# A new order of slots, paired weighted sums and a rearranged beginning in a fused GCN, attention and layer-norm kernel

## The diff under test

The pieces of a step get other slots on all engines. The weighted sums are made two at a time, in every fourth slot, with six units in the ring of `pt` and three tiles instead of four in the ring of row scores. The halves of the GCN product and the groups of queries and keys use the two banks in another order, and the stack of keys of the second group is loaded one step later in the queue. At the beginning the GCN weight and its bias have a semaphore of their own, the product waits for the first remainder alone, and GpSimd adds the bias of the first graph before it splits the other weights. Two rows of ones per stack, before written by GpSimd, are loaded from a small tile. The mask of the row scores is made six slots later, that of the column scores keeps its slot. TensorE gets 5 matmuls after the transposes of the adjacency and 9 behind the first GCN product whose results nobody reads.

```diff
@@ -45,9 +45,10 @@
     TILES = G * QUAD
     UNITS = TILES // 2
     ST_BANKS = 3
-    MS_RING, PT_RING = 4, 4
+    MS_RING, PT_RING = 3, 6
     LN1_STEPS, LN2_STEPS = 12, 32
     LOADS = 3 * 16
+    WARM = 5, 9
...
@@ -239,11 +241,16 @@
                 sp.dma_start(adj_raw[:, tiles, :], adj.rearrange("(t p) m -> p t m", p=P)[:, tiles, :]).then_inc(adj_loaded[h], 16)
             sp.dma_start(x_raw[:, :, :], x_v[0][:, 0:2, :]).then_inc(x_loaded, 16)
             sp.dma_start(o[:, 2:4, :], x_v[0][:, 2:4, :]).then_inc(x_late, 16)
-            sp.dma_start(wg_raw, w_gcn.rearrange("(c p) d -> p c d", p=P)).then_inc(w_loaded, 16)
+            sp.dma_start(wg_raw, w_gcn.rearrange("(c p) d -> p c d", p=P)).then_inc(g_loaded, 16)
+            sp.dma_start(bias_g[:, :], b_gcn.partition_broadcast(P)).then_inc(g_loaded, 16)
             sp.dma_start(wp_raw, w_proj.rearrange("(c p) d -> p c d", p=P)).then_inc(w_loaded, 16)
             sp.dma_start(wq_raw, w_qkv.rearrange("(c p) d -> p c d", p=P)).then_inc(w_loaded, 16)
-            for tile, row in ((bias_g, b_gcn), (bias_p, b_proj), (gamma, ln_gamma), (beta, ln_beta)):
+            for tile, row in ((bias_p, b_proj), (gamma, ln_gamma), (beta, ln_beta)):
                 sp.dma_start(tile[:, :], row.partition_broadcast(P)).then_inc(w_loaded, 16)
+            sp.wait_ge(ones_made, 1)
+            for n in range(4):
+                row = k_stack[n // 2][KS + n % 2:KS + n % 2 + 1, :, :].rearrange("o h n -> o (h n)")
+                sp.dma_start(row.rearrange("o (a b) -> o a b", b=N // 8).bitcast(f32), ones[:, :]).then_inc(ones_loaded, 16)
 
...
@@ -284,20 +291,21 @@
                     sp.dma_start(out_v[index(b)], o[:, :, :]).then_inc(stored, 16)
 
             def step(i):
-                if not first_step(i):
-                    load_x(minus(i, -2), 0)
+                if i != 0:
+                    load_stack(i, 1, 1)
                 if i == 0:
                     load_stack(0, 1, 0)
-                    load_stack(0, 1, 1)
                 load_c(minus(i, 1), 1)
                 if not first_step(i):
                     load_x(minus(i, -2), 1)
+                if i == 0:
+                    load_stack(0, 1, 1)
                 load_stack(minus(i, -1), 0, 0)
                 load_stack(minus(i, -1), 0, 1)
                 load_c(i, 0)
+                load_x(minus(i, -3), 0)
                 if not filling(i):
                     load_stack(minus(i, -1), 1, 0)
-                    load_stack(minus(i, -1), 1, 1)
                 store(minus(i, 2))
 
             run(sp, step)
@@ -322,7 +330,13 @@
                         last = nc.tensor.transpose(ps[:, m, t * P:(t + 1) * P], adj_raw[:, t, m * P:(m + 1) * P], ident[:, :])
                     if h == 1:
                         last.then_inc(adj_t_made, 1)
-            pe.wait_ge(ones_made, 2)
+
+            def keep_warm(count):
+
+                for _ in range(count):
+                    nc.tensor.matmul(ps[:, AV, 0:2 * P], adj_raw[:, 0, 0:P], adj_raw[:, 0, 0:2 * P], start=True, stop=True)
+
+            keep_warm(WARM[0])
 
             def aggregate(b, c, half):
 
...
@@ -346,11 +360,11 @@
                 if live(b):
                     h, n = t // 2, t % 2
                     if n == 0:
-                        pe.wait_ge(w_lo_set, len(weights))
+                        pe.wait_ge(w_lo_set, 1)
                         pe.wait_ge(z_lo_set, upto(C, b, C))
-                        if b != 1:
-                            wait(pe, qk_lo_set, upto(2 * G, minus(b, 1), h + 3))
-                    rows, dst = slice(t * P, (t + 1) * P), ps[:, misc_bank(h), n * D:(n + 1) * D]
+                        if h == 1 and b != 1:
+                            wait(pe, qk_lo_set, upto(2 * G, minus(b, 1), 3))
+                    rows, dst = slice(t * P, (t + 1) * P), ps[:, misc_bank(1 - h), n * D:(n + 1) * D]
                     last = split_sum(dst, [((z_hi[:, c, rows], z_lo[:, c, rows]), (wg_hi[:, c, :], wg_lo[:, c, :]))
                                            for c in range(C)])
                     if n == 1:
...
@@ -360,11 +374,9 @@
                 if live(b):
                     if b == 1:
                         pe.wait_ge(qk_lo_set, upto(2 * G, 0, 2 * G))
-                    if c == 1:
-                        wait(pe, v_set, upto(2, minus(b, 1), 2))
-                        pe.wait_ge(y_set, upto(T, b, T))
-                    else:
-                        wait(pe, o_set, upto(2, minus(b, 3), 1))
+                    wait(pe, v_set, upto(2, minus(b, 1), c + 1))
+                    wait(pe, o_set, upto(2, minus(b, 3), c + 1))
+                    pe.wait_ge(y_set, upto(T, b, T))
                     for t in range(T):
                         last = nc.tensor.transpose(ps[:, misc_bank(c), t * P:(t + 1) * P],
                                                    y[:, parity(b), t, c * P:(c + 1) * P], ident[:, :])
...
@@ -374,14 +386,15 @@
 
                 if live(b):
                     if g == 0 and which == 0:
+                        pe.wait_ge(w_lo_set, len(weights))
                         pe.wait_ge(yt_lo_set, upto(C, b, C))
                     if g and b == 0:
                         pe.wait_ge(v_set, which + 1)
                     elif g:
                         pe.wait_ge(qk_lo_set, upto(2 * G, b, which + 1))
                         pe.wait_ge(z_lo_set, clipped(C, minus(b, -1), which + 1))
-                    elif which:
-                        wait(pe, o_set, upto(2, minus(b, 3), 2))
+                        if which:
+                            pe.wait_ge(r_set, clipped(2, minus(b, -1), 1))
                     cols = slice(which * D + g * P, which * D + (g + 1) * P)
                     split_sum(ps[:, misc_bank(2 * g + which), :],
                               [((wq_hi[:, c, cols], wq_lo[:, c, cols]), (yt_hi[:, c, :], yt_lo[:, c, :]))
...
@@ -475,7 +484,7 @@
                         pe.wait_ge(v_set, upto(2, b, 2))
                     pe.wait_ge(p_exp, upto(2 * UNITS, b, 2 * (g * 2 * T + 2 * m + 2)))
                     for j in range(J):
-                        u = 2 * m + j // 2
+                        u = b * UNITS + g * 2 * T + 2 * m + j // 2
                         h = g * J + j
                         last = nc.tensor.matmul(ps[j * HD:(j + 1) * HD, AV, :], v[:, parity(b), m, h * HD:(h + 1) * HD],
                                                 pt[:, u % PT_RING, j % 2, :], start=m == 0, stop=m == T - 1)
@@ -487,37 +496,30 @@
                     score_t(*unit_of_slot(i, s))
                     score(i, 2 * s)
                     score(i, 2 * s + 1)
-                    if s % 2 == 1:
-                        n = (s - 15) % 16 // 2
-                        weigh(i if s == 15 else minus(i, 1), n // T, n % T)
-                    if s == 0 and i != 0:
-                        values(i, 1)
-                    if s in (0, 1) and i == 0:
-                        queries_keys(0, 1, s)
-                    if s in (1, 4):
-                        project(back, s // 4)
-                    if s == 3:
+                    if s % 4 == 1:
+                        for n in (s // 2, s // 2 + 1):
+                            weigh(minus(i, 1), n // T, n % T)
+                    if s in (0, 1):
+                        values(i, s)
+                    if s in (2, 3):
+                        if i == 0:
+                            queries_keys(0, 1, s - 2)
+                        project(back, s - 2)
+                    if s == 4:
+                        transpose_y(front, 0)
                         transpose_y(front, 1)
-                        transpose_y(front, 0)
-                    if s in (5, 6):
-                        queries_keys(front, 0, s - 5)
-                    if 7 <= s < 11:
-                        c, half = ((s - 7) % 2, (s - 7) // 2) if first_step(i) else ((s - 7) // 2, (s - 7) % 2)
+                    if s in (6, 7):
+                        queries_keys(front, 0, s - 6)
+                    if 8 <= s < 12:
+                        c, half = ((s - 8) % 2, (s - 8) // 2) if first_step(i) else ((s - 8) // 2, (s - 8) % 2)
                         aggregate(first, c, half)
-                    if filling(i):
-                        if s in (11, 12):
-                            gcn(first, 2 * s - 22)
-                            gcn(first, 2 * s - 21)
-                        if s in (13, 14):
-                            values(front, s - 13)
-                    else:
-                        if s in (11, 12):
-                            queries_keys(front, 1, s - 11)
-                        if s in (13, 14):
-                            gcn(first, 2 * s - 26)
-                            gcn(first, 2 * s - 25)
-                        if s == 15:
-                            values(front, 0)
+                    if s in (12, 15) and not filling(i):
+                        queries_keys(front, 1, s // 15)
+                    if s in (13, 14):
```

(154 more changed lines are left out.)

10 lines of the change are left out of this document (4 added, 6 removed).

## The computation

```python
d = rsqrt(adj.sum(1))
gcn = (adj * d[:, None] * d[None, :]) @ (x @ w_gcn) + b_gcn
y = layernorm(x + gcn)
q, k, v = split_heads(y @ w_qkv)
p = softmax(where(adj == 0, -inf, q @ k.T / sqrt(32)))
o = (p @ v) @ w_proj + b_proj
out = layernorm(y + o + layernorm(o) * gamma + beta)
```

## Baseline

| | before |
|---|---|
| median of 3 executions | 954.25 us (952.54 to 958.52) |
| the profiled execution's own time | 956.08 us |
| span of its profile | 954.3 us |
| PE (TensorE matmul) busy | 873.3 us, 92% |
| DVE (VectorE) busy | 785.0 us, 82% |
| ACT (ScalarE) busy | 754.7 us, 79% |
| POOL (GpSimd) busy | 139.4 us, 15% |
| chain that ended last | PE 73%, DVE 13%, DMA 4%, ACT 4%, issue 4% |

### Profiler output for the unedited kernel

How to read it: one execution, slowest core, us unless ns; L and a number is a source line. 1 busy time by engine, 2 the same in 40 slices (tenths; PEclk the granted TensorE clock), 3 DMA queues, 4 the chain that set the end, 5 groups by cost and what they waited for, 6 DMA issues and landing times.

```text
span 954.3 us, 15520 instructions
## 1 busy us (share of the span) xinstructions
PE 873.3 (92%) x4656; PEld 539.9 (57%) x4656; DVE 785.0 (82%) x2384; ACT 754.7 (79%) x1875; POOL 139.4 (15%) x115
## 2 busy tenths in 40 slices
PE   4667999999999999999999999999999999989792
PEld 4555656565565656565565656556565656545341
DVE  7566777889898988889898888989888898877855
ACT  4145888888888888888888888888888888899970
POOL 6201010112111110212111111211211021111111
PEclk8788999999999999999999999999999999999997
DMA  4287455462645655263555636164565626264001
GB/s 143 50 109 97 67 79 78 66 80 61 86 80 68 101 78 91 53 85 64 79 90 79 100 58 86 55 87 86 68 100 74 83 58 86 48 89 67 2 24 44
DMA packets 48866, 71.51 MB, mean 75 GB/s; under 512 B 5008, under 2 KB 23440, under 8 KB 48784
## 3 DMA queue, kind: packets, MB, share of 16 engines
q1 hardware_dynamic: 48784, 70.54, 48.0%
HBM read 11.27 MB, written 8.39 MB: 21 GB/s over the span
## 4 chain that ended last, share of the span: by engine, by line
PE 73%; DVE 13%; DMA 4%; ACT 4%; issue 4%; POOL 1%; SPq 1%; DVEq 0%; POOLq 0%
PE ps L313 24%; PE ps L480 11%; PE ps L464 10%; PE ps L467 10%; PE ps L444 10%; PE ps L339 8%; DVE neg_s L772 4%; DVE y L815 2%; ACT neg_s L593 2%; DVE stats L779 2%; DMA k_stack<-stage_lo 1%; DVE yt_lo L719 1%; ACT pt L585 1%; DMA q_stack<-c_rows 1%; DMA beta<-in_L_gnn_ln_beta 1%
## 5 line engine op out<-in xcount | busy, mean ns | idle before, releaser
L593 ACT ACTIVATE neg_s<-neg_s,neg_max 128x512 f32<-128x512 f32 x512 | 368.7, 722 | 66.3 <-DVE neg_max L772 64.8
L772 DVE CUSTOM_DVE_ANT_0 neg_s<-ps,negmask 128x512 f32<-128x512 f32 x512 | 332.5, 686 | 64.0 <-PE ps L444 34.9
L585 ACT ACTIVATE pt<-ps 128x512 f32<-128x512 f32 x512 | 274.1, 590 | 16.9 <-PE ps L467 16.7
L467 PE MATMUL ps<-q_stack,k_stack 98*128 98x512 f32 x512 | 268.9, 583 | 3.3 <-DMA q_stack<-c_rows 3.1
L464 PE MATMUL ps<-negmask_t,ident_b 128*128 128x512 bf16 x512 | 199.4, 389 | 7.2 <-ACT pt L585 7.2
L444 PE MATMUL ps<-k_stack,q_stack 96*128 96x512 f32 x512 | 173.1, 413 | 8.8 <-DVE neg_max L772 5.9
L480 PE MATMUL ps<-pt,v 128*32 128x512 f32 x1024 | 136.2, 604 | 0.0
L444 PEld LDWEIGHTS ps<-k_stack,q_stack 96*128 96x128 f32 x512 | 98.3, 193 | 45.0 <-DVE neg_max L772 17.2
L464 PEld LDWEIGHTS ps<-negmask_t,ident_b 128*128 128x128 bf16 x512 | 49.4, 96 | 118.6 <-issue 86.1
L467 PEld LDWEIGHTS ps<-q_stack,k_stack 98*128 98x128 f32 x512 | 102.6, 200 | 4.4 <-DMA q_stack<-c_rows 3.9
L931 POOL TENSOR_TENSOR xb<-x_raw,bias_g 128x512 f32<-128x512 f32 x31 | 39.9, 1288 | 438.0 <-DMA x_raw<-in_x 438.0
(11 more groups left out here) (94 smaller groups left out, 1401.1 us busy)
## 6 DMA issues: line engine op xcount, KB each, us to landing
q_stack<-stage_hi SPq DMA_DIRECT2D x64, 256.0 KB, 5.9
k_stack<-stage_hi SPq DMA_DIRECT2D x64, 256.0 KB, 8.2
q_stack<-stage_lo SPq DMA_DIRECT2D x32, 256.0 KB, 5.6
k_stack<-stage_lo SPq DMA_DIRECT2D x32, 256.0 KB, 9.8
out<-o SPq DMA_DIRECT2D x16, 512.0 KB, 3.2
x_raw<-in_x SPq DMA_DIRECT2D x31, 256.0 KB, 3.4
pt<-in_adj SPq DMA_DIRECT2D x2, 512.0 KB, 4.1
q_stack<-c_rows SPq DMA_DIRECT2D x64, 8.0 KB, 1.9
```

The source lines that it names most:

```text
L467: nc.tensor.matmul(ps[:, bank, :], k_stack[parity(b)][0:KC, h, m * P:(m + 1) * P], q_stack[parity(b)][0:KC, h, :], start=False, stop=True) ...
L585: nc.scalar.activation(pt[:, u % PT_RING, n, :], ps[:, st_bank(u, n)[0], :], ACT.Exp).then_inc(p_exp, 1)
L593: nc.scalar.activation(neg_s[:, k % MS_RING, :], neg_s[:, k % MS_RING, :], ACT.Exp, bias=neg_max[:, parity(b), col], scale=-1.0, accum_out ...
L772: nc.vector.tensor_tensor_reduce(out=neg_s[:, k % MS_RING, :], in0=ps[:, SA + (k if k < 4 else k + 1 if k < 20 else k + 2) % 2, :], in1=ne ...
```

## Timing with the edit

Run time stayed within half a per cent, down by 0.37%.

The changed kernel takes 952.53 us (median of 17 executions, 950.45 to 955.46) where the kernel before, timed beside it, takes 956.87 us. The ratio is 0.9963, with a 95% interval of 0.9950 to 0.9977. The forecast was 925 us, 904 to 944: the sign was right, and six sevenths of the gain did not come.

What follows compares the result with a forecast made beforehand. The prediction took TensorE's own stream and waits to bound the steady part. From 954 us it took 14 for waits, 11 for paired sums and 5 at the beginning, giving 924; it predicted 925 us, range 904 to 944.

Steps and rivals of the forecast that it cites:

- 14 us of waits: Steady part: more slots between maker and reader remove about 14 of 16.7 us waiting for normalized y and its transpose's remainder.
- 11 us through paired weighted sums: Four of eight slowed products per graph go, 4 x 16 x 0.18 = 11.5 us; counted as 11 us.
- 5 us at the beginning: GCN product's 2.9 us wait for unread weights goes, and extra matmuls act where granted clock was 0.73; together 5 us.
- TensorE sets the pace of the steady part: From 263 to 800 us TensorE is busy 523.1 of 537 us; only shortening its stream or waits moves the end.
- One reading: Steady part: the first queries wait for the remainder of y's transpose, 9.9 us.
- the strongest way to no gain: TensorE waits in short slots for row scores, 0.2 us in 12 slots over 16 graphs: 38 us, about 962 us.
- the end keeps its time: The end of the kernel keeps its order; no gain or loss was counted there.

## Review

### Why the prediction was wrong: the gain was there, and was spent on new waits

The forecast took three gains off the 954 us, 14 us of waits, 11 us through paired weighted sums and 5 us at the beginning, and put nothing against them for waits that the new order would make. That is the step that failed: two kinds of wait grew, and the three small edits that take them away gave back 28 us.

The main cause of the small gain is a small load that lands late. For each half of a graph's heads VectorE copies a row of constants out of PSUM (the maximum and the logarithm of the sum of each row of scores), and two loads of 8 KB then bring it into the stack that the column scores read. In the new order the next graph's keys are loaded one slot later (a step moves the pipeline on by one graph, and is cut into 16 slots), and VectorE copies the row later. So the row is asked for 6.0 us behind three loads of 256 KB, where it was 8.3 us, and is needed 4.6 us after that, where it was 5.8 (medians over the steps). Its load took up to 4.9 us in the steady part, before up to 3.2. With only the two calls in the queue exchanged, so that the row goes first, the kernel took 936.07 us instead of 952.53. The second cause is VectorE's own order in slots 7 to 10; with its second addition and one split a slot later as well, the kernel took 924.51 us, where the forecast was 925.

The two causes don't lie in the same place (us, one profiled execution of each kernel; the mark is in the third full step):

| | to the mark | twelve steps | rest |
|---|---|---|---|
| before | 165.8 | 656.2 | 132.3 |
| changed | 169.7 | 646.6 | 135.4 |
| and the row's load first | 159.2 | 641.5 | 132.6 |
| and VectorE's two pieces later | 161.1 | 627.9 | 135.8 |

In the twelve steps VectorE's pieces are worth 13.6 us and the load 5.1; most of what the load is worth lies in the beginning. With both causes away the steps gain 28.3 us, of 25 forecast. That the whole comes out at the forecast is still luck in part. At the beginning the exchange also takes away a wait of 3.1 us for the same row that the kernel before had, and that no term counted, while the end takes 3.5 us longer than before. The other parts of the change (the rings, the banks, the masks, the rows of ones, the extra matmuls) were not tried alone.

Point by point:

- That TensorE sets the pace of the steady part, so that only its own stream and its waits count, was right. It was busy 97% of that stretch before and after.
- That about 14 of 16.7 us of waiting for the normalized y and for the remainder of its transpose go: right. Both are gone from the rows of TensorE's waits, and a wait at the transposes of 3.7 us is left. One reading was wrong without harm: it was not the first product of queries that waited for the remainder but the second half of the projection, which needed its bank.
- That pairs of sums gain 11 us: the number came, the working only in part. With single sums in the changed kernel it took 10.8 us more. The forecast counted only the slower product behind a sum. That a pair itself takes 1.86 us and not twice 0.99 comes on top; by the lengths of the slots (2.1 us for a pair, twice 1.2 for single sums) the 64 pairs should save about 19 us, and part of this went into the waits that the pairs brought. What they are worth with those waits away was not measured.
- That the beginning gains 5 us: wrong. It lost 3.9 us. The first GCN product, which was to start earlier because it no longer waits for other weights, started at 24.36 us, before at 24.17: its own weight was ready earlier, but GpSimd's additions of the bias ran beside VectorE's splits of x, which then took 1.29 and 1.38 us instead of 0.34 and 0.49. Moving these additions brought the start to 22.24 us and the end nowhere. At the first scores the changed kernel was still 2.3 us ahead, and 32 us later, at the first row's transpose, 0.2 us. It had stood 3.9 us for the first keys, before 0.8, and had yet to make the products of the values with which the kernel before had filled this time; that cause is read from the traces and not tried. From the transpose to the mark in the third full step it lost 4 us, 83.0 for 78.9: TensorE waited 4.2 us for the row's load near 95 us, where the kernel before had waited 3.1, and its matmuls behind the wait ran at a lower granted clock. With the row ahead of the keys this stretch took 74.7 us.
- That the two banks and three tiles of row scores could make TensorE wait in slots made short by the pairs was named as the strongest way to no gain, priced at 0.2 us in each of 12 slots, 38 us in all, and left out of the sum. Slot 8 stood 0.65 us for VectorE, and this came with the pairs: with single sums it did not stand. Slot 10 stood 1.0 us for it, and this did not come with the pairs: the wait is there with single sums too. The other slots had no wait for VectorE. The queue of loads, the main cause, was in no sentence.
- That the end keeps its time: it took 3.1 us more behind the last full steps. With the row's load first it took 132.6 us, as before, and with VectorE's pieces later as well 135.8; its cause is open.

How the two causes hide each other is the lesson of the runs. With VectorE's addition alone moved, nothing was gained (954.4 us), because the row's load was late anyway; with the addition and the split moved, 9.4 us; with the load alone moved, 16.5 us; with the load moved, VectorE's two pieces gave a further 11.6 us.

The Trainium skill, page "DMA: Bandwidth & Descriptors", section "Two DMAs through the same engine are not ordered", says that within one queue of one DMA engine descriptors start in order. The traces agree: asked for ahead of the keys the rows took 1.8 us to land (median over the steady part); behind them the median was 3.3 us, and with VectorE's second addition moved 4.3 us, at most 6.6.

### What to carry to other kernels

When a new order takes waits away, follow each small load that a later slot needs back to its issue, and see what larger loads stand ahead of it in the same queue now: here the place of 16 KB behind or ahead of 768 KB decided over 16 of 952 us. A run in which a wait vanishes and the time stays says that another wait ends at the same place; look for it there before the theory is given up. And measure a reordering in a table by slot, before against after: the slots that grew name the new waits at once, while TensorE's busy and idle time in the steady part were the same in both kernels to 0.3 us.

### What the runs showed of the hardware

GpSimd's additions over 128x512 elements slowed VectorE's instructions beside them by about three to four times, 1.29 us for 0.34 and 1.38 for 0.49; with the additions moved away the short times were back. The Trainium skill, page "GPSIMD Engine Reference", section "1. Specifications", says that the two share their interfaces to SBUF, with contention where VectorE has two inputs in SBUF or runs in a mode with two ports; the second of these instructions has two such inputs and agrees, and for the first no run shows its mode.

A wait of TensorE can cost more than its length. Behind the wait of 4.2 us near 95 us the granted clock was 0.69 over 10 us, and six products took 2.57 us that take 1.39 us at 1.00. It need not: behind the wait of 3.1 us at the same place the kernel before had a granted clock of 1.00.
